# A four-layer Flamingo-style kernel on eight cores: low halves moved between VectorE and GpSimd, split load waits, full-height operands, new instruction orders

## The chip, the cores and the metric

The kernel runs on one Trainium2 chip, on all 8 cores, as one program. Each core takes 8 of the 64 batches (512 rows of x) and holds its own copy of the weights; the cores exchange nothing. The time is the device time of one launch, in microseconds, of the slowest core. Lower is better.

## What is computed

Four residual layers over x (64 x 64 rows of 256), each gated by a tanh of a scalar:

```python
x = x + tanh(g_xattn[0]) * attn0(layernorm(x), ctx, ctx)         # 32 query heads, 8 kv heads of 8, keys and values are ctx
x = x + tanh(g_ffn[0])   * bitffn(layernorm(x))                  # BitLinear: x rounded to 8 bits, w to -1, 0, 1; silu(gate) * val
x = x + tanh(g_xattn[1]) * latent_attn(layernorm(x), ctx)        # 16 heads, low-rank q and kv, rope on ctx
x = x + tanh(g_ffn[1])   * moe(layernorm(x))                     # 8 experts of 176, the best 2, softmax of their scores

q_r = einsum('bshq,hqr->bhsr', (x @ Wq.T) through w_kc_q, W_qr)  # latent_attn: the products of its weights
k_r = einsum('bld,hdr->bhlr', kv_rope, W_kr)
attn = softmax(einsum('bhsr,bhlr->bhsl', q_r, k_r)); out = (attn @ kv_rope through w_kc_kv) @ Wo.T
```

## The kernel before, in words

A core handles its 512 rows as four tiles t = 0..3 of 128 rows. Four stages follow one another for each tile: `a_` (first attention), `f_` (the BitLinear layer), `l_` (latent attention), `e_` (experts). The stages of different tiles overlap. Beside them run the weight products of the latent attention, in four groups g of four heads: `u_product`, `v_product`, `a_product` (which makes wA) and `b_product` (which makes wB).

The order of the work on each engine is written out by hand. `in_order` (lines 70 to 79) takes pairs of a function and its position numbers, one for each tile or group, and issues the calls in the order of the numbers. Each engine runs its list strictly in that order; a step that waits for a semaphore holds everything behind it on that engine. There are five lists: GpSimd (POOL), ScalarE (ACT), TensorE (PE), VectorE (DVE), and the plain sequence of transfers on SyncE (SP).

Precision comes from splitting: a value is kept as a 16-bit high half and a 16-bit low half, and a product is three matmuls. The high half is a copy on ScalarE, the low half is "value minus high half" on another engine. So the latent attention has, for each tile t and half b: `l_exps` (exp, then the high half, ACT L807 and L812), `l_plow` (low half, DVE L1664), `l_weighted` (PE), `l_context` (DVE L1695), `l_chigh` (ACT L830), `l_clow` (DVE L1704), `l_outp` (PE L1279). The experts have for each tile and chunk c: `e_hid` (PE L1338), `e_silu` (ACT), `e_scale` (DVE L1760), `e_high` (ACT), `e_low` (DVE L1771), `e_outp` (PE L1381). The low halves of the expert weights w1 and w2 are made on GpSimd in two steps: a scaling in place (L467, L478) and a subtraction (L472, L483).

Softmax sums of the latent attention: `l_sums` (L1231) counts with 32 matmuls into 16 rows of a bank, `l_rsum` on VectorE makes the reciprocal and its two halves in rows 0 to 15 and 32 to 47 (L1674, L1681, L1684), `l_recips` (L1246) spreads them to all 128 rows.

Several matmuls have fewer than 128 rows of operands: the bias product of `f_prod` has 6 (L1113), the maxima in `l_scores` 16 (L1218), `l_recips` 48 (L1246), `e_spread` 24 (L1360). Their neighbours in program order have 128.

The latent weights are loaded by `head_weights(g)` on SyncE, seven transfers on one semaphore; `u_product` waits for all seven (`pe.wait_ge(m_ld[p], 112 * (g // 2 + 1))`). The expert weights are loaded after group 3 is finished, and `w1_high` (L696) waits for both of their transfers on ScalarE.

## Time and profile before

| | us |
|---|---|
| time, median of 3 runs (lowest to highest) | 203.15 (202.50 to 203.26) |
| the profiled execution, its own time | 204.24 |
| its span on the slowest core (core 2) | 202.2 |
| spans of all eight cores | 192.0 to 202.2 |
| TensorE busy | 173.7 |
| VectorE busy | 149.5 |
| ScalarE busy | 112.7 |
| GpSimd busy | 95.0 |
| transfers | 17.07 MB |

The profile is one execution, of its slowest core. Busy times overlap between engines. A busy TensorE is not TensorE at its peak: its matmuls take twice as long where its clock is granted at half, and the row PEclk tells that in tenths of full speed. Idle time of an engine counts only where that engine, or one that waits for it, is the one that sets the end.

### The profile page before, as it was taken

The page shows a single profiled execution, that of the slowest core. Times are in us where ns is not written, and L with a number is a line of the kernel's source. Part 1 is how long each engine was busy: PE and PEld are TensorE (multiplying, and loading weights), DVE is VectorE, ACT ScalarE, POOL GpSimd, SP SyncE. Part 2 cuts the span into 40 slices and gives each one's busy share as a digit, 9 for nine tenths or more (in the row PEclk, how much of TensorE's full clock was granted, in tenths as well). Part 3 has the DMA queues.
Part 4 walks back from the last instruction along what each step waited for, and adds up shares of the span by engine and source line. Part 5 has one row for each costly group of instructions (what it writes and reads, how often), then busy time and mean ns, then how long its engine had stood idle before and what let it go on. Part 6 is the DMA issues. An engine that isn't in the chain of part 4 may idle for free.

```text
span 202.2 us, 4415 instructions; the slowest of 8 cores (192.0 to 202.2 us)
## 1 busy us (share of the span) xinstructions
PE 173.7 (86%) x1655; PEld 117.0 (58%) x1658; DVE 149.5 (74%) x300; ACT 112.7 (56%) x219; POOL 95.0 (47%) x146
## 2 busy tenths in 40 slices
PE   7759995699799999999896569579969789999994
PEld 2214852385364325648674547346647669799883
DVE  3699369998952657979663995985899995795852
ACT  2324899579575235745766347424635177763930
POOL 6598789698641033452013962920244575032000
PEclk9995799979965579999999666957999969999999
DMA  5999999930650000000980000000000000001000
GB/s 83 313 307 346 308 303 286 256 92 3 178 187 3 0 0 0 3 0 2 294 275 8 0 0 3 0 3 0 2 3 0 3 2 3 0 21 34 3 26 26
DMA packets 6579, 17.07 MB, mean 84 GB/s; under 512 B 1952, under 2 KB 3360, under 8 KB 5920
## 3 DMA queue, kind: packets, MB, share of 16 engines
q1 hardware_dynamic: 6560, 16.81, 28.0%
q8 instruction: 13, 0.21, 0.4%
q14 instruction: 6, 0.05, 0.1%
HBM read 16.26 MB, written 0.52 MB: 83 GB/s over the span
## 4 chain that ended last, share of the span: by engine, by line
PE 53%; DVE 19%; DMA 9%; issue 7%; POOL 7%; ACT 2%; SPq 1%; DVEq 0%; ACTq 0%
PE bank L1381 7%; DMA arena<-in_w2T 7%; PE bank L1338 6%; PE bank L1112 5%; PE bank L1279 5%; PE bank L978 4%; PE bank L1113 3%; DMA kT<-in_kT 2%; POOL rcol L431 2%; DVE arena L1681 2%; PE bank L1360 2%; PE bank L1231 2%; PE bank L1263 2%; PE bank L1014 2%; PE bank L961 1%
## 5 line engine op out<-in xcount | busy, mean ns | idle before, releaser
L211 POOL TENSOR_TENSOR arena<-arena,half 128x1 f32<-128x1 f32 x16 | 9.4, 587 | 27.3 <-DVE arena L202 27.3
L1170 PE MATMUL bank<-arena,wA 128*128 128x128 f16 x192 | 14.9, 242 | 2.1 <-DVE arena L1655 2.0
L1338 PE MATMUL bank<-arena,w1T 128*128 128x128 f16 x264 | 16.1, 219 | 0.0
L1381 PE MATMUL bank<-w2T,arena 128*128 128x256 f16 x132 | 15.6, 273 | 0.0
L866 ACT ACTIVATE arena<-bank,late 128x128 f32<-128x128 f32 x44 | 12.5, 370 | 5.4 <-PE bank L1338 5.4
L1338 PEld LDWEIGHTS bank<-arena,w1T 128*128 128x128 f16 x264 | 15.3, 98 | 0.2
L1279 PE MATMUL bank<-wB,arena 128*128 128x256 f16 x96 | 14.3, 312 | 0.9 <-DVE arena L1704 0.8
L1170 PEld LDWEIGHTS bank<-arena,wA 128*128 128x128 f16 x192 | 13.3, 110 | 3.0 <-issue 2.7
L1381 PEld LDWEIGHTS bank<-w2T,arena 128*128 128x128 f16 x132 | 12.8, 98 | 1.5
L226 ACT ACTIVATE arena<-xs,arena 128x256 f32<-128x256 f32 x16 | 9.4, 595 | 6.9 <-POOL arena L213 6.8
L1279 PEld LDWEIGHTS bank<-wB,arena 128*128 128x128 f16 x96 | 10.2, 110 | 4.0 <-ACT arena L830 0.8
L1527 DVE TENSOR_REDUCE arena<-bank 128x8 f32<-128x512 f32 x16 | 10.6, 684 | 2.2 <-PE bank L1014 2.0
L1112 PE MATMUL bank<-wgv,arena 128*128 128x512 bf16 x29 | 11.3, 471 | 0.4 <-issue 0.4
L1664 DVE TENSOR_TENSOR arena<-arena 128x512 f16<-128x512 f32 x8 | 10.0, 1247 | 1.9 <-ACT arena L812 1.9
L1760 DVE SCALAR_TENSOR_TENSOR arena<-arena,bank 128x512 f32<-128x512 f32 (+1 forms) x12 | 7.3, 640 | 4.9 <-PE bank L1360 3.3
L1014 PE MATMUL bank<-arena 64*128 64x512 f16 x16 | 6.6, 428 | 5.0 <-DVE arena L1527 4.6
L467 POOL TENSOR_SCALAR arena<-arena 128x1408 f32<-128x1408 f32 x2 | 7.6, 3786 | 7.0 <-ACT w1T L696 7.0
L718 ACT ACTIVATE arena<-bank 128x512 f32<-128x512 f32 x16 | 8.9, 592 | 2.7 <-PE bank L1043 2.6
L1655 DVE SCALAR_TENSOR_TENSOR arena<-bank,arena 128x512 f16<-128x512 f32 x8 | 5.5, 688 | 6.4 <-ACT arena L790 6.4
L478 POOL TENSOR_SCALAR arena<-arena 128x1536 f32<-128x1536 f32 (+1 forms) x2 | 7.5, 3764 | 5.6 <-ACT w2T L701 5.6
L520 POOL TENSOR_SCALAR arena<-arena 128x1024 f32<-128x1024 f32 x4 | 4.5, 1120 | 11.2 <-DVE arena L1608 11.2
L830 ACT ACTIVATE arena<-arena 128x512 f16<-128x512 f32 x8 | 5.0, 627 | 8.4 <-DVE arena L1695 8.4
(208 smaller groups left out, 466.2 us busy)
## 6 DMA issues: line engine op xcount, KB each, us to landing
arena<-in_w SPq DMA_DIRECT2D x3, 1024.0 KB, 14.0
arena<-in_Wq SPq DMA_DIRECT2D x4, 512.0 KB, 7.4
arena<-in_Wo SPq DMA_DIRECT2D x4, 512.0 KB, 8.1
arena<-in_Cq SPq DMA_DIRECT2D x4, 384.0 KB, 7.2
arena<-in_w1T SPq DMA_DIRECT2D x1, 1408.0 KB, 8.0
arena<-in_w2T SPq DMA_DIRECT2D x1, 1408.0 KB, 13.4
halves<-in_halves SPq DMA_DIRECT2D x1, 960.0 KB, 20.9
arena<-in_Dq SPq DMA_DIRECT2D x4, 192.0 KB, 5.7
```

The source lines that it names most:

```text
L211: g.tensor_tensor(ln.rs[:, p, :], ln.ve[:, p, :], half[:, :], ALU.pow).then_inc(ln.rstd, 1)
L226: a.activation(dst, src, ACT.Identity, scale=ln.rs[:, p, :], bias=ln.sh[:, p, :]).then_inc(ln.xn, 1)
L718: a.activation(PT1[:, p, j], bank[4 + j % 2][:, :], ACT.Exp, scale=8.0 ** -0.5 / (S_Q * S_K)).then_inc(a_exp, 1)
L866: last = a.activation(sh4[:, p, j * P:(j + 1) * P], bank[HID4[(p + c) % 2]][:, (j - j0) * P:(j - j0 + 1) * P], ACT.Silu, bias=b1c[:, j:j + ...
L1014: pe.matmul(bank[MAX1[j % 2 if t < 2 else 0]][:, :], qA[0:64, p, b, 2 * gp:2 * gp + 2, :].rearrange("p g n -> p (g n)"), kA[0:64, p, b].re ...
L1112: pe.matmul(dst, xqT[:, p, c, :], wgv[:, c, cols], start=(c == 0), stop=False)
L1170: last = pe.matmul(bank[1][:, k * P:(k + 1) * P], wA[:, wp, c, pair * P:(pair + 1) * P], xT3[:, p, xp, c, :], start=(n == 0), stop=(n == 5))
L1279: last = pe.matmul(bank[7][:, 0:D], cT[:, p, cp, k, :], wB[:, wp, k, :], start=(k == 0 and n == 0), stop=(k == PAIRS1 - 1 and n == 2))
L1338: last = pe.matmul(bank[HID4[(p + c) % 2]][:, (j - j0) * P:(j - j0 + 1) * P], w1T[:, wp, k, j * P:(j + 1) * P], xT4[:, p, xp, k, :], start ...
L1381: last = pe.matmul(bank[6][:, 0:D], hs[:, p, hp, j * P:(j + 1) * P], w2T[:, wp, j, :], start=False, stop=(j == EB - 1 and n == 2))
L1527: v.tensor_reduce(mx1[:, p, gp, 8 * b:8 * b + 8], bank[MAX1[j % 2 if t < 2 else 0]][:, :].rearrange("p (k n) -> p k n", k=8), AX.X, ALU.ma ...
L1664: v.tensor_tensor(PT3[:, p, 1, b], PTf[:, b], PT3[:, p, 0, b], ALU.subtract).then_inc(l_pl, 1)
```

## The change

Six things are done together.

1. `head_weights` uses two semaphores. The transfers of Dq, Cq and ET come first, and `u_product` waits only for these (64); Wq, Ckv and Wo follow, and `a_product` waits for them (48). Group 0 is issued ahead of `tables` and `kTs`.
2. `l_plow`, `l_clow` and `e_low` move from VectorE to GpSimd, with the same operands.
3. The low halves of w1 and w2 become one fused instruction on VectorE instead of two on GpSimd; the semaphore w_sc goes.
4. Operands get 128 rows, padded with zeros: the bias product (rpart, rqT, bgv), the maxima (nm3), `l_recips` (rr3) and `e_spread` (cT16).
5. `l_sums` writes four groups of 32 rows, heads dealt over them, and `l_rsum` works on all 128 rows, with a column of -1 and 0 that makes the high and low halves in one tile. The sums go to columns 128 to 255 of the bank in which `l_maxT` uses columns 0 to 127, so `l_sums` of tile t now waits for `l_nmax` of tile t+1, and `l_maxT` for the reciprocal of two tiles before.
6. All four order lists are new. Among their differences: `a_trans` of tile 0 stands ahead of the 12 matmuls of `warm_up`; `rstd` of the second norm stands ahead of `bias_scale` and of the `b2` steps on GpSimd; `w1_high` stands behind `l_qevac(0)` of tile 2 and `l_nmax` of tile 1 on ScalarE; on GpSimd `e_low(1)` and `e_low(2)` of tile 1 stand behind `e_comb` of tile 3.

```diff
-                for dst, name in ((dq_in, "Dq"), (cq_in, "Cq"), (wq_in, "Wq"), (ckv_in, "Ckv"), (wo_in, "Wo")):
-                    sp.dma_start(dst[:, p], d[name][g]).then_inc(m_ld[p], 16)
+                sp.dma_start(dq_in[:, p], d["Dq"][g]).then_inc(m_ldu[p], 16)
+                sp.dma_start(cq_in[:, p], d["Cq"][g]).then_inc(m_ldu[p], 16)
                 for r in range(2):
-                    sp.dma_start(et_in[RR * r:RR * r + RR, p, :, r, :], d["ET"][g][:, r]).then_inc(m_ld[p], 16)
+                    sp.dma_start(et_in[RR * r:RR * r + RR, p, :, r, :], d["ET"][g][:, r]).then_inc(m_ldu[p], 16)
+                sp.dma_start(wq_in[:, p], d["Wq"][g]).then_inc(m_ldw[p], 16)
...
-                pe.wait_ge(m_ld[p], 112 * (g // 2 + 1))
+                pe.wait_ge(m_ldu[p], 64 * (g // 2 + 1))
...
+            def l_plow(b):
+
+                def f(t, p):
+                    g.wait_ge(l_ph, 2 * t + b + 1)
+                    g.tensor_tensor(PT3[:, p, 1, b], PTf[:, b], PT3[:, p, 0, b], ALU.subtract).then_inc(l_pl, 1)
+                return f
...
+            def w1_low(c, p):
+
+                v.wait_ge(w_hi, c + 1)
+                v.scalar_tensor_tensor(w1T[:, 1, c], w1f[:, c], S_W1, w1T[:, 0, c], ALU.mult, ALU.subtract).then_inc(w_lo, 1)
...
                 pe.wait_ge(l_pl, 2 * t + 2)
+                pe.wait_ge(l_nm, min(t + 2, TILES))
...
-                    for n, (k, pp) in enumerate((k, pp) for k in range(PAIRS1) for pp in range(2)):
-                        last = pe.matmul(bank[3][32:48, 64 * b:64 * b + 64], cnt[:, k, :], PT3[:, p, pp, b, 64 * k:64 * k + 64],
-                                         start=(n == 0), stop=(n == 2 * PAIRS1 - 1))
+                    for n, (kh, pp, kl) in enumerate((kh, pp, kl) for kh in range(2) for pp in range(2) for kl in range(4)):
+                        k = 4 * kh + kl
+                        last = pe.matmul(bank[3][32 * kl:32 * kl + 32, P + 64 * b:P + 64 * b + 64], cnt[:, k, :], PT3[:, p, pp, b, 64 * k:64 * k + 64],
+                                         start=(n < 4), stop=(n >= 12))
...
-                        v.tensor_scalar(rr3[0:16, p], rs3[:, p], S_R, None, ALU.mult).then_inc(l_rh, 1)
-                    else:
-                        v.wait_ge(l_rh, t + 1)
-                        v.scalar_tensor_tensor(rr3[32:48, p], rs3[:, p], S_R, rr3[0:16, p], ALU.mult, ALU.subtract).then_inc(l_rl, 1)
...
+                        v.tensor_scalar(rh3[:, p], rs3[:, p], S_R, lowrow, ALU.mult, ALU.mult).then_inc(l_rh, 1)
+                    else:
+                        v.wait_ge(l_rh, t + 1)
...
+                        v.scalar_tensor_tensor(rr3[:, p], rs3[:, p], S_R, rh3[:, p], ALU.mult, ALU.add).then_inc(l_rl, 1)
```

Parts of two order lists after the change (GpSimd first, then ScalarE), each function with its positions by tile:

```diff
+                (rstd(g, ln2), (23, 33, 34, 38)),
+                (bias_scale, (28,)),
+                (b2_parts, (52, 53, 76)),
+                (l_plow(0), (55, 58, 62, 65)),
+                (l_plow(1), (57, 59, 63, 66)),
+                (l_clow(0), (60, 64, 69, 72)),
+                (l_clow(1), (61, 67, 70, 73)),
+                (rstd(g, ln4), (68, 71, 74, 78)),
+                (e_comb, (75, 77, 83, 84)),
+                (e_low(0), (79, 82, 87, 90)),
+                (e_low(1), (80, 85, 88, 91)),
+                (e_low(2), (81, 86, 89, 92)))
...
+                (l_qevac(0), (79, 88, 93, 104)),
+                (l_nmax, (87, 94, 105, 113)),
+                (w1_high, (96, 107)),
```

## Rows read from the trace of the kernel before

**Rows 1.** The page, part 2: granted clock, and TensorE's busy tenths in 40 slices.

```profile
PE   7759995699799999999896569579969789999994
PEclk9995799979965579999999666957999969999999
```

**Rows 2.** Windows A:B: length, busy (count) of PE, PEld, DVE, ACT, POOL, clock, DMA.

```profile
56.00:93.00 37.00, 36.48 (x211) 18.82 (x215) 24.27 (x68) 19.49 (x38) 12.09 (x34) 0.77 0.07 24
120.00:163.00 43.00, 35.21 (x412) 25.08 (x413) 35.81 (x58) 20.27 (x35) 16.62 (x15) 0.86 0.01 2
163.00:202.00 39.00, 36.38 (x440) 31.55 (x438) 25.68 (x67) 21.86 (x68) 8.51 (x27) 0.96 0.05 15
```

**Rows 3.** Timeline of GpSimd (start, us, line, operation, shape, idle before), expert weights.

```profile
109.36 3.77 POOL L467 TENSOR_SCALAR arena<-arena 128x1408 f32<-128x1408 f32 x1 [7.01 <-ACT w1T L696]
...
125.30 7.49 POOL L478 TENSOR_SCALAR arena<-arena 128x1536 f32<-128x1536 f32 x2 [5.64 <-ACT w2T L701]
...
146.24 2.67 POOL L472 TENSOR_TENSOR w1T<-arena,w1T 128x1408 f16<-128x1408 f32 x1
...
155.42 2.90 POOL L483 TENSOR_TENSOR w2T<-arena,w2T 128x1536 f16<-128x1536 f32 x1
```

**Rows 4.** Timeline of VectorE, instructions that overlap GpSimd's long ones.

```profile
116.67 2.87 DVE L1664 TENSOR_TENSOR arena<-arena 128x512 f16<-128x512 f32 x1
...
129.49 2.99 DVE L1684 SCALAR_TENSOR_TENSOR arena<-arena 16x128 f16<-16x128 f32 x1
...
146.47 2.99 DVE L1664 TENSOR_TENSOR arena<-arena 128x512 f16<-128x512 f32 x1
...
155.48 2.92 DVE L1727 TENSOR_TENSOR arena<-arena 128x64 f32<-128x64 f32 x1
```

**Rows 5.** Groups of instructions by form: the same VectorE work undisturbed (mean ns).

```profile
L1704 DVE TENSOR_TENSOR arena<-arena 128x512 f16<-128x512 f32 x8 | 5.5, 683 | 0.0
```

**Rows 6.** Timeline of TensorE, latent attention, with the idle time before each.

```profile
116.13 0.39 PE L1246 MATMUL bank<-arena,halves 48*128 48x64 f16 x8 [2.12 <-issue]
...
120.29 2.72 PE L1170 MATMUL bank<-arena,wA 128*128 128x128 f16 x24 [1.86 <-DVE arena L1655]
...
126.01 1.55 PE L1170 MATMUL bank<-arena,wA 128*128 128x128 f16 x24
...
132.59 0.58 PE L1246 MATMUL bank<-arena,halves 48*128 48x64 f16 x8 [3.28 <-issue]
...
149.56 1.09 PE L1231 MATMUL bank<-arena,halves 128*16 128x64 f16 x32 [1.88 <-issue]
...
161.81 0.29 PE L1308 MATMUL bank<-gw,arena 128*128 128x8 f16 x6 [1.37 <-issue]
```

**Rows 7.** Timeline of ScalarE: the wait for the expert weights, and a maxima copy.

```profile
107.89 1.38 ACT L696 ACTIVATE w1T<-arena 128x1408 f16<-128x1408 f32 x1 [2.79 <-DMA arena<-in_w2T]
...
139.03 0.27 ACT L799 ACTIVATE arena<-bank 16x128 bf16<-16x128 f32 x1 [1.54 <-PE bank L1200]
```

**Rows 8.** Timeline of TensorE in the BitLinear layer: 128 rows, then 6, then 128.

```profile
87.09 0.61 PE L1112 MATMUL bank<-wgv,arena 128*128 128x512 bf16 x2
87.63 0.39 PE L1113 MATMUL bank<-bgv,arena 6*128 6x512 bf16 x1
87.94 0.61 PE L1112 MATMUL bank<-wgv,arena 128*128 128x512 bf16 x2
```

**Rows 9.** Timeline of GpSimd ahead of the BitLinear layer.

```profile
39.71 3.52 POOL L431 TENSOR_SCALAR rcol<-late,rgam 16x1 f32<-16x1 f32 x2
```

**Rows 10.** Timeline of ScalarE: the first normalisation of the second norm.

```profile
52.88 0.60 ACT L226 ACTIVATE arena<-xs,arena 128x256 f32<-128x256 f32 x1 [2.16 <-POOL arena L213]
```

**Rows 11.** Timeline of TensorE: the u product of group 1.

```profile
38.86 1.36 PE L961 MATMUL bank<-arena 96*64 96x128 f32 x16 [1.51 <-DMA arena<-in_ET]
```

**Rows 12.** Timeline of both engines: first product of the maxima, and its reduction.

```profile
9.31 0.39 PE L1014 MATMUL bank<-arena 64*128 64x512 f16 x1
...
12.86 1.89 DVE L1527 TENSOR_REDUCE arena<-bank 128x8 f32<-128x512 f32 x3
```

More of the change, by code:

```diff
@@ L309, in build @@
         xqT = m2.take([2, 2, P], BF16)
-        rpart = m2.take([2, 6], BF16)
         rres = m2.take([2, 2])
-        rqT = m2.take([2, P], BF16, rows=6)
+        rqT = m2.take([2, P], BF16)
         gh = m2.take([2, 4])
@@ L338, in build @@
         cres = m4.take([2, 2, 8])
-        cT16 = m4.take([2, P], BF16, rows=3 * GATES)
+        cT16 = m4.take([2, P], BF16)
         hs = m4.take([2, 2, EB * P], F16)
@@ new lines, in e_comb, with e_low @@
+                g.tensor_copy(cpart[:, p, 0:3, 16:24], cres[:, p, 1].unsqueeze(1).broadcast_to([P, 3, EXPERTS])).then_inc(e_cc, 1)
+            def e_low(c):
+                def f(t, p):
+                    part = slice(CHUNKS4[c][0] * P, CHUNKS4[c][1] * P)
+                    g.wait_ge(e_hh, 3 * t + c + 1)
+                    if t >= 2 and c == 0:
+                        g.wait_ge(e_y, 3 * t - 3)
+                    g.tensor_tensor(hs[:, p, 1, part], hf[:, p, part], hs[:, p, 0, part], ALU.subtract).then_inc(e_hs, 1)
+                return f
@@ L1418, in _ @@
-                (l_query(1), (119, 129, 139, 149)),
-                (l_pass1(0), (120, 127, 137, 148)),
-                (l_pass1(1), (122, 133, 142, 153)),
-                (l_maxT, (125, 135, 145, 157)),
-                (l_scores(0), (128, 138, 150, 160)),
-                (l_scores(1), (130, 141, 154, 163)),
-                (l_weighted(0), (132, 151, 165, 170)),
-                (l_sums, (136, 147, 159, 168)),
-                (l_recips(0), (140, 152, 162, 172)),
-                (l_recips(1), (143, 156, 164, 175)),
@@ new lines, in _ @@
+                (f_htrans, (100, 104, 115, 118)),
+                (f_outp, (103, 108, 117, 122)),
+                (l_trans, (113, 121, 126, 138)),
+                (l_query(0), (116, 124, 132, 144)),
+                (l_query(1), (119, 129, 137, 150)),
+                (l_pass1(0), (120, 128, 136, 148)),
+                (l_pass1(1), (123, 131, 141, 154)),
+                (l_maxT, (125, 133, 146, 157)),
+                (l_scores(0), (127, 140, 149, 158)),
+                (l_scores(1), (130, 143, 153, 161)),
@@ new lines, in _ @@
+                (l_weighted(0), (134, 155, 164, 173)),
+                (l_sums, (135, 147, 159, 165)),
+                (l_recips(0), (139, 152, 163, 171)),
+                (l_recips(1), (142, 156, 166, 175)),
+                (l_weighted(1), (145, 160, 167, 177)),
+                (l_outp(0), (151, 168, 174, 182)),
+                (l_outp(1), (162, 170, 176, 183)),
+                (e_trans, (169, 178, 187, 196)),
+                (e_score, (172, 181, 195, 203)),
+                (e_hid(0), (179, 185, 194, 206)),
@@ L1444, in _ @@
+                (e_hid(1), (180, 188, 201, 208)),
+                (e_hid(2), (184, 191, 205, 216)),
+                (e_combT, (186, 193, 207, 213)),
+                (e_spread(0), (189, 197, 209, 217)),
+                (e_spread(1), (190, 198, 211, 219)),
+                (e_spread(2), (192, 202, 212, 222)),
+                (e_outp(0), (199, 210, 218, 223)),
+                (e_outp(1), (200, 214, 220, 224)),
+                (e_outp(2), (204, 215, 221, 225)))
         @block.vector
@@ L1622, in l_zero @@
                 v.wait_ge(a_x, TILES)
[L1623 to L1624 removed]
+                v.memset(nm3[:, :, :].rearrange("p a n -> p (a n)"), 0.0).then_inc(l_z, 1)
             def l_keys_low(r, p):
@@ L1889, in constants @@
     late["rowsel"] = (r[:16, None] // 8 == np.arange(2)[None, :]).astype(f)
-    sel1 = np.zeros((16, PAIRS1, P), np.uint16)
-    cnt = np.zeros((P, PAIRS1, 16), np.uint16)
+    sel1 = np.zeros((P, PAIRS1, P), np.uint16)
+    selr = np.zeros((P, PAIRS1, P), np.uint16)
+    cnt = np.zeros((P, PAIRS1, 32), np.uint16)
     for pair in range(PAIRS1):
+        group, at = 32 * (pair % 4), 2 * (pair // 4)
         for k in range(2):
             sel1[2 * pair + k, pair, 64 * k:64 * k + 64] = 1
-            cnt[64 * k:64 * k + 64, pair, 2 * pair + k] = 1
+            for row in (at + k, at + k + 4):
+                selr[group + row, pair, 64 * k:64 * k + 64] = 1
+                cnt[64 * k:64 * k + 64, pair, row] = 1
+    cnt[0:64, 0:4, 8:] = 1
+    late["lowrow"] = np.where((r % 32 >= 4) & (r % 32 < 8), -1.0, 0.0).astype(np.float32)[:, None]
     unit = np.arange(EB * P) // EH
```

458 lines of the change are left out of this document (209 added, 249 removed).

## The prediction

> **What bounds the kernel now.** I began with the page's clock row and TensorE's busy tenths [rows 1]. TensorE is busy in nearly every slice, so it is the first suspect, but two kinds of slices stand out: some with a busy share of 5 to 7 tenths, and some with a granted clock of 5 to 7 tenths. The windows sort them by stage [rows 2]. In the BitLinear stage (56 to 93 us) TensorE is busy 36.48 of 37.00 us at a granted clock of 0.77: it is the bound, part of it at the lower of its two levels (1.2 GHz, the other being 2.4). In the last stage (163 to 202) it is busy 36.38 of 39.00 at 0.96: bound, little to win. In the latent attention (120 to 163) it is busy 35.21 of 43.00 at 0.86, and VectorE as long, 35.81: here TensorE waits. The timeline tells for what. Five of its gaps, 2.12, 1.86, 3.28, 1.88 and 1.37 us, come to 10.5 us [rows 6]. At the same moments VectorE works on instructions of 2.87, 2.99, 2.99 and 2.92 us [rows 4], though the same kind of work on the same shape takes 0.68 us undisturbed [rows 5], and one of the four has 16 rows of 128 elements only. They end about where a long GpSimd instruction ends: 129.49 + 2.99 = 132.48 beside 125.30 + 7.49 = 132.79, 146.47 + 2.99 = 149.46 beside 146.24 + 2.67 = 148.91, 155.48 + 2.92 = 158.40 beside 155.42 + 2.90 = 158.32 [rows 3, 4]. So the bound of this stage is VectorE held up by GpSimd's expert weights, with TensorE waiting behind it. All four have operands in the arena (SBUF) only.
>
> **The change part by part**, against the profiled execution: span 202.2, its own time 204.24, which is 1.1 over the median of 203.15.
>
> *Expert low halves to VectorE, other low halves to GpSimd (parts 2 and 3).* Two scalings of 3.77 and a pair of 7.49, and four subtractions of some 2.7 leave GpSimd: 25.7 us [rows 3]. VectorE gets four fused instructions with 1408, 1408, 1536 and 1280 elements; at 0.683 us for 512 [rows 5] they are at most 7.5 us. It gives away 16 low halves of 512 (0.68 each), and of the experts' twelve eight of 512 and four of 384: about 18.5 us, without what they were stretched. GpSimd pays for one 512 x 2.90 / 1536 = 0.97 us, so 26 us in all: its load stays, in pieces of 1 us instead of 3 to 4. The gaps of rows 6 don't vanish: each hides a chain (sum, reciprocal, two halves) that takes time anyway. I leave 0.7 us for each, as of an ordinary VectorE instruction, and take 10.5 - 3.5 = **7.0 us** off; bounds 0 and 10.5. What comes back: VectorE's SBUF-only instructions can now meet a GpSimd piece of up to 0.97 us. The two reciprocal halves of a tile are on TensorE's path; half a piece for each of four tiles gives **+2.0**, bounds 0 and +8 (both halves, always a full piece).
>
> *Clock in the same stage.* After the gap of 1.86 us 24 matmuls took 2.72 us, later the same 24 took 1.55 [rows 6]. The window's 0.86 means that 0.28 of 43 us, 12 us, ran at 1.2 GHz, which costs 6 us of 2.4 GHz work [rows 2]. The gaps of rows 6 come before such stretches. With fewer and shorter gaps I take half back, **3.0 us**; bounds 0 and 6. Of the 8.5 us that the 0.77 costs in the BitLinear stage by the same rule I take nothing: TensorE is dense there before and after, and why this core is low is not seen from here; bounds -4 and +2.
>
> *`w1_high` later.* ScalarE sat 2.79 us at 105 to 108 for the expert weights, with copies for TensorE queued behind it [rows 7]. Two of these, `l_qevac(0)` of tile 2 and `l_nmax` of tile 1, now go first; `l_qevac(1)`, `l_tevac` and the revacs still stand behind. **1.0 us**, bounds 0 and 2.8.
>
> *Operands of 128 rows (part 4).* Two matmuls of 512 columns and the 6-row one repeat every 87.94 - 87.09 = 0.85 us [rows 8]. The pair itself leaves no seam, but the 6-row one starts only when the pair is over, and the next pair when it is over. One 512-column matmul at the higher level is 512 / 2.4 GHz = 0.213 us, three are 0.64: 0.2 us too much, 16 times, 3.2 us in a stage in which TensorE is the bound. I take 3.0. `l_scores` (8), `l_recips` (8) and `e_spread` (12) have seams of the same kind; the nearest price is again 0.2, so 5.6 us, and as the first two sit in a stage with idle TensorE I take 2.0. Together **5.0 us**, bounds 0 and 8.8. Zeros in the added rows cost no columns.
>
> *Sums in four groups (part 5).* The 32 matmuls take 1.09 us [rows 6], four tiles 4.4. Dealt over four column groups they may overlap: **1.0 us**, bounds 0 and 3. But the sums now wait for the maxima of the next tile, and in the new TensorE list `l_maxT` of tile 2 stands right ahead of `l_sums` of tile 1. TensorE then waits for a ScalarE copy of 0.27 us and whatever is ahead of it; queued behind the wait are `l_sums`, `l_pass1` and `l_scores`. Three such places at 0.5 us: **+1.5**, upper bound 3 x 1.54, the wait of rows 7 the other way round, = 4.6.
>
> *Orders and waits ahead of the BitLinear stage (parts 1 and 6).* TensorE waited 1.51 us for the last transfer of group 1's weights [rows 11], and ET, now third, was the last. ScalarE waited 2.16 us for GpSimd's first `rstd` of the second norm [rows 10], which stood behind the bias chain, of which two instructions on a single element took 3.52 us [rows 9], and the b2 steps; it now stands ahead of all of these. Against it: the 12 warm-up matmuls now follow `a_trans` of tile 0, at some 7.5 us, and `l_keys` gets its tables behind group 0. Before, the first maxima product started at 9.31 and its reduction at 12.86, so there is slack of 3.5 us [rows 12]; 13 matmuls of 512 columns at 1.2 GHz are 13 x 0.427 = 5.5 us, so about 1.5 us of the delay shows. 1.5 + 2.16 - 1.5 makes **2.0 us**; bounds 6 off (all these waits and the GpSimd chain of 3.52) and 2 more.
>
> *Experts.* `e_low` costs 0.97 where it cost 0.68, TensorE is busy 36.38 of 39.00 [rows 2] with matmuls of other tiles: nothing, bounds -1 and +3. If that cover is gone, 0.3 us a time.
>
> Sum: -7.0 + 2.0 - 3.0 - 1.0 - 5.0 - 1.0 + 1.5 - 2.0 = -15.5, from 204.2 to 188.7; with the 1.1 between profile and median, 187.6. I say **188 us**. What is late next is TensorE itself in every stage.
>
> **Rivals.** *The two engines only change places (chance 0.19).* The pieces on GpSimd hold up VectorE as often as the long ones did, and the gaps and the cold clock stay. For it: the victims of rows 4 show that any SBUF-only instruction waits to the end of a GpSimd one, and GpSimd's load stays at about 95 us. Against it: a stretch can be no longer than a piece, 0.97 instead of 3. Without the 7.0 - 2.0 and the 3.0 it is 188 + 8 = 196. The Trainium skill, on "Perfetto Trace Analysis", section "Optimizing Scalar/DVE Operations", says that GpSimd and VectorE share a read port, "so offloading operations between those two might not help"; by that rule it would be this rival, and the trace agrees as to the waiting, not as to its length for short pieces.
>
> *GpSimd becomes the last link; slower (chance 0.10).* All 28 low halves now stand in one strict queue with `rstd` and `e_comb`. Between exp and `l_weighted`, between `l_context` and `l_outp`, and between `e_scale` and `e_outp` TensorE must wait for them; `e_low(1)` of tile 1 even stands behind `e_comb` of tile 3, which needs that tile's routing. If a low half shows with a fraction of its time, the gain is gone at 15.5 / 28 = 0.55 us each; if each shows with 0.97 and the clock gain of 3 goes too, it is 188 + 27 + 3 = 218, and half way, 0.7 each, 188 + 20 = 208. Against it: between these points TensorE has the steps of other tiles, and it was busy 35.21 and 36.38 us in these two windows [rows 2].
>
> *The loads and the seams don't bind (0.11).* The split wait, the new heads of the lists and the 128-row operands do nothing, because the steps in front wait for something else: 188 + 2 + 5 = 195. TensorE's full windows speak against it for the seams.
>
> *TensorE stays at the higher level (0.12).* The other half of the 6 us and 4 us of the BitLinear stage: 188 - 7 = 181, or a little less.
>
> **How the numbers follow.** Forecast as summed, 183 to 193: 0.46. The remaining 0.02 is no change for causes not seen. The likeliest gives 188. 0.5% is about 1.0 us, what a measurement of this kernel can tell from no change. Of the rival at 196 some falls near 203: its upper bound is 196 + 6 (the +8 instead of +2). So faster 0.83, same 0.06, slower 0.11. The range takes in 181 and 196 with their bounds: **178 to 201**; outside are the slower rival and the tails.
>
> **What would show it.** After the change VectorE has no instruction of 2.9 us in the latent attention, its stretched ones are 1 to 1.3 us; VectorE's busy time falls from 149.5 to about 130, GpSimd stays near 95. `f_prod` repeats every 0.65 us instead of 0.85. TensorE's gaps over 1 us between 108 and 163 go from 10.5 us to under 5, and the clock there rises over 0.9. Behind each `l_maxT` TensorE has a new gap of about half a microsecond. The first maxima product starts at 13 to 14 us, yet the BitLinear stage begins earlier than before by some 2 us. The forecast is wrong if TensorE's longest waits are for GpSimd's low halves, or if the gaps are there under another name.

## The result, and the profile after

The changed kernel takes 167.88 us (167.17 to 169.59) against 203.2 us (202.5 to 203.4) of before beside it: a ratio of 0.825, interval 0.821 to 0.830. I had said 188 us and a range from 178 to 201. The direction was right, the size was missed by 20 us. A program on all cores has a fast state and a slow one, in which the cores of a die show a lower granted clock and the time is some per cent longer: the profile of before (204.24 us) and part of the executions behind its 204.8 to 205.3 us in the later sessions are slow, while its fast ones there take 201.3 to 204.8 us.

The page of the kernel after (its slowest core, span 165.6 us): busy time, then the slices and TensorE's granted clock, which answer to [rows 1].

```profile
PE 150.1 (91%) x1658; PEld 108.9 (66%) x1658; DVE 117.2 (71%) x275; ACT 112.8 (68%) x219; POOL 98.8 (60%) x168
...
PE   0589999499999999999999999989899999999983
...
PEclk9999999955589999999999999999999999999999
```

TensorE is the bound nearly everywhere, and one dent of the clock is left, at 33 to 46 us. To see where 36.6 us of span went I cut both slowest cores at the same three places: the first BitLinear product, the first latent query product, and the last output product of the latent attention. Windows of before (length, busy and count of PE, PEld, DVE, ACT, POOL, granted clock, DMA share, GB/s):

```profile
0.00:62.48 62.48, 50.82 (x334) 30.42 (x335) 46.99 (x96) 39.05 (x64) 48.02 (x76) 0.87 0.74 216
62.48:89.65 27.17, 26.96 (x136) 11.39 (x138) 18.42 (x47) 14.08 (x26) 8.84 (x21) 0.79 0.00 1
89.65:167.08 77.43, 63.58 (x774) 46.70 (x774) 62.09 (x103) 40.27 (x72) 32.07 (x24) 0.87 0.12 39
167.08:202.20 35.12, 32.30 (x417) 28.48 (x413) 21.98 (x56) 19.35 (x59) 6.03 (x25) 1.00 0.05 16
```

The same of after:

```profile
0.00:59.30 59.30, 49.85 (x334) 28.91 (x335) 40.50 (x86) 38.00 (x60) 38.48 (x58) 0.88 0.68 210
59.30:79.59 20.29, 20.29 (x158) 12.68 (x158) 18.61 (x53) 14.88 (x27) 13.84 (x34) 1.00 0.14 51
79.59:131.89 52.30, 49.39 (x760) 38.72 (x758) 40.92 (x94) 40.46 (x74) 27.71 (x37) 1.00 0.17 57
131.89:165.60 33.71, 30.54 (x416) 28.54 (x413) 17.20 (x45) 19.48 (x60) 18.75 (x40) 1.00 0.05 18
```

Each window splits in three: TensorE's idle time is length less busy; what the clock costs is length times (1 - clock), as in the prediction; the rest is work at full clock.

| us, before -> after | idle | clock | rest | stage |
|---|---|---|---|---|
| first attention | 11.7 -> 9.4 | 8.1 -> 7.1 | 42.7 -> 42.8 | 62.5 -> 59.3 |
| BitLinear layer | 0.2 -> 0 | 5.7 -> 0 | 21.3 -> 20.3 | 27.2 -> 20.3 |
| latent attention | 13.9 -> 2.9 | 10.1 -> 0 | 53.4 -> 49.4 | 77.4 -> 52.3 |
| experts | 2.8 -> 3.2 | 0 -> 0 | 32.3 -> 30.5 | 35.1 -> 33.7 |
| sum | -13.1 | -16.8 | -6.7 | -36.6 |

The clock column also counts the time in which TensorE stood idle at 1.2 GHz: 3.8 us in before's latent attention, so that 8.4 of the 10.1 us fall on work. The split is that of one core of each kernel. By the same rule over the whole span, the clock costs 13.6 to 25.5 us on the eight cores of before and 1.7 to 6.8 us on those of after, so the loss is smaller on every core. By stage it moves: before's BitLinear layer takes 27.2 to 27.3 us on two cores, 24.7 on two, and 22.3 to 22.5 at full clock on four.

The gaps of [rows 6] have become these (TensorE's timeline, last column the idle time ahead and its releaser), and 24 products that took 2.72 us now take 1.54:

```profile
93.10 1.54 PE L1196 MATMUL bank<-arena,wA 128*128 128x128 f16 x24 [0.39 <-DVE arena L1685]
...
95.73 0.42 PE L1263 MATMUL bank<-arena,halves 128*32 128x64 f16 x32 [0.34 <-ACT arena L824]
...
103.84 0.42 PE L1263 MATMUL bank<-arena,halves 128*32 128x64 f16 x32 [0.57 <-POOL arena L636]
```

The BitLinear products [rows 8] repeat every 75.86 - 75.21 = 0.65 us instead of 0.85:

```profile
75.21 0.59 PE L1138 MATMUL bank<-wgv,arena 128*128 128x512 bf16 x2
75.64 0.38 PE L1139 MATMUL bank<-bgv,arena 128*128 128x512 bf16 x1
75.86 0.59 PE L1138 MATMUL bank<-wgv,arena 128*128 128x512 bf16 x2
```

And where long GpSimd work stood [rows 3], GpSimd has pieces (timeline of GpSimd, then of VectorE). The first piece is stretched from 1.09 us, the length of an undisturbed one, to 2.06: it ends at 110.63, 0.94 us after VectorE's 1.75 us instruction is over (109.69). The wait goes both ways.

```profile
108.57 2.06 POOL L636 TENSOR_TENSOR arena<-arena 128x512 f16<-128x512 f32 x1 [2.78 <-ACT arena L837]
110.81 1.09 POOL L636 TENSOR_TENSOR arena<-arena 128x512 f16<-128x512 f32 x1 [0.17 <-ACT arena L837]
```

```profile
107.94 1.75 DVE L1792 SCALAR_TENSOR_TENSOR w2T<-arena,w2T 128x1536 f16<-128x1536 f32 x1
```

### The profile page after: what moved, and what is told of

The parts are those of the page before. It is cut to its first block, busy times and chain, and to the rows that moved or that the text cites. A ratio compares the mean times of both kernels' runs of the same rounds, so it can differ in the third digit from the quotient of the medians.

```text
span 165.6 us, 4426 instructions; the slowest of 8 cores (161.6 to 165.6 us)
## 1 busy us (share of the span) xinstructions
PE 150.1 (91%) x1658; PEld 108.9 (66%) x1658; DVE 117.2 (71%) x275; ACT 112.8 (68%) x219; POOL 98.8 (60%) x168
## 4 chain that ended last, share of the span: by engine, by line
PE 73%; DMA 10%; DVE 7%; ACT 4%; issue 3%; SPq 1%; POOL 1%; DVEq 0%; ACTq 0%
PE bank L1369 9%; PE bank L1412 9%; DMA arena<-in_w2T 8%; PE bank L1310 6%; PE bank L1004 4%; PE bank L1138 4%; PE bank L1086 4%; PE bank L1040 3%; PE bank L1067 3%; PE bank L986 3%; DMA kT<-in_kT 3%; PE bank L1069 3%; PE bank L1014 2%; PE bank L1294 2%; PE bank L1139 2%
## 5 line engine op out<-in xcount | busy, mean ns | idle before, releaser
L636 POOL TENSOR_TENSOR arena<-arena 128x512 f16<-128x512 f32 x8 | 10.2, 1275 | 14.7 <-ACT arena L837 14.7
L215 POOL TENSOR_TENSOR arena<-arena,half 128x1 f32<-128x1 f32 x16 | 8.9, 558 | 13.6 <-DVE arena L204 13.6
L230 ACT ACTIVATE arena<-xs,arena 128x256 f32<-128x256 f32 x16 | 9.6, 600 | 10.1 <-POOL arena L217 9.8
L1412 PE MATMUL bank<-w2T,arena 128*128 128x256 f16 x132 | 15.5, 272 | 0.0
L620 POOL TENSOR_TENSOR arena<-arena 128x512 f16<-128x512 f32 (+1 forms) x12 | 12.0, 1014 | 5.8 <-ACT arena L903 3.2
L1196 PE MATMUL bank<-arena,wA 128*128 128x128 f16 x192 | 12.4, 220 | 0.4 <-DVE arena L1685 0.4
L1196 PEld LDWEIGHTS bank<-arena,wA 128*128 128x128 f16 x192 | 11.1, 98 | 0.8 <-issue 0.5
L1310 PE MATMUL bank<-wB,arena 128*128 128x256 f16 x96 | 11.6, 272 | 0.0
L628 POOL TENSOR_TENSOR arena<-arena 128x512 f16<-128x512 f32 x8 | 8.7, 1090 | 4.7 <-ACT arena L855 4.7
L1310 PEld LDWEIGHTS bank<-wB,arena 128*128 128x128 f16 x96 | 9.1, 97 | 1.5 <-issue 0.3
L903 ACT ACTIVATE arena<-arena 128x512 f16<-128x512 f32 (+1 forms) x12 | 7.0, 605 | 4.1 <-DVE arena L1774 4.1
L1138 PE MATMUL bank<-wgv,arena 128*128 128x512 bf16 x32 | 9.5, 380 | 0.0
L1067 PE MATMUL bank<-arena 128*128 128x256 f16 x32 | 9.4, 316 | 0.1
L1069 PE MATMUL bank<-arena 80*128 80x256 f16 x32 | 9.3, 314 | 0.0
```

The lines of the kernel that those rows point to most:

```text
L620: g.tensor_tensor(hs[:, p, 1, part], hf[:, p, part], hs[:, p, 0, part], ALU.subtract).then_inc(e_hs, 1)
L636: g.tensor_tensor(PT3[:, p, 1, b], PTf[:, b], PT3[:, p, 0, b], ALU.subtract).then_inc(l_pl, 1)
L1067: pe.matmul(dst, kA[:, p, b, 2 * pair:2 * pair + 2, :].rearrange("p k n -> p (k n)"), qA[:, p, b].rearrange("p g n -> p (g n)"), start=Tru ...
L1069: last = pe.matmul(dst, kB[0:80, p, b, 2 * pair:2 * pair + 2, :].rearrange("p k n -> p (k n)"), qB[0:80, p, b].rearrange("p g n -> p (g n) ...
L1138: pe.matmul(dst, xqT[:, p, c, :], wgv[:, c, cols], start=(c == 0), stop=False)
L1196: last = pe.matmul(bank[1][:, k * P:(k + 1) * P], wA[:, wp, c, pair * P:(pair + 1) * P], xT3[:, p, xp, c, :], start=(n == 0), stop=(n == 5))
```

## The experiments

All were run beside the kernel before, which took 204.8 to 205.3 us (medians) in these sessions. Stages are given as first attention / BitLinear layer (called ternary network in some expectations) / latent attention / experts, on the slowest core.

### What GpSimd's long operations cost

**e1**: before, with the expert weights' low halves alone changed.

```diff
-                g.tensor_scalar(w1f[:, c], w1f[:, c], S_W1, None, ALU.mult).then_inc(w_sc, 1)
...
-                g.tensor_tensor(w1T[:, 1, c], w1f[:, c], w1T[:, 0, c], ALU.subtract).then_inc(w_lo, 1)
...
+                v.scalar_tensor_tensor(w1T[:, 1, c], w1f[:, c], S_W1, w1T[:, 0, c], ALU.mult, ALU.subtract).then_inc(w_lo, 1)
```

> The kernel before with one part of the change: the low halves of w1 and w2 are four fused instructions on VectorE instead of eight on GpSimd, everything else and all orders as before. Theory L (the long GpSimd instructions and the low clock behind them are the cost of the latent attention stage): the five gaps of 10.5 us go down to some 3 and half or more of the cold time comes back, so 203 falls to 184 to 190, and no VectorE instruction of 2.9 us is left there. Rival O (the new orders made the gain): VectorE only gets the 7.5 us on top, the gaps stay under another name, 200 to 205.

Measured: 190.06 us (187.18 to 191.25), stages 64.6 / 26.8 / 61.8 / 35.0. Four VectorE instructions of 1.5 to 1.75 us take 15 us off, nearly all of it in the latent attention, which takes 59.5 to 61.8 us on every core instead of 72 to 77; its idle time falls from 13.9 to 4.5 us and the clock's loss from 10.1 to 1.9 on core 2, the slowest in both.

**e5**: e1, with GpSimd's long work put back on data nobody waits for.

```diff
+                part = dwgv[:, 0:1408]
+                g.tensor_scalar(part, part, 1.0, None, ALU.mult).then_inc(w_sc, 1)
...
+                g.tensor_tensor(dlow[:, 0:1408], dwgv[:, 0:1408], dlow[:, 0:1408], ALU.subtract).then_inc(w_dl, 1)
```

> The kernel of the first experiment (before, with the low halves of the expert weights fused on VectorE: 190.1 us) and, on GpSimd at the places of the old code, the same eight long operations with the same waits ahead of them, but on the ternary weights that nobody needs any more, so that no other engine ever waits for them. Nothing of the output changes. Theory (GpSimd's long operations hold VectorE up while both work, by sharing its access to the memory): the latent attention goes from some 61 us back to 72 to 77, VectorE's operations of 0.7 us show 2.8 to 3.0 us again beside them, and the time is 200 to 205 us. Rival (what cost time was the order of GpSimd's work and who waited for it, so that the gain came from what stood behind those operations on GpSimd): GpSimd's queue is as full as before, but if only rstd waits behind them, the time is 190 to 194 us and no short VectorE operation is stretched.

Measured: 210.22 us (204.0 to 211.3), above the expected range, the latent attention 77.9 to 80.7 us on all eight cores. VectorE now has the fused instructions and the waits beside GpSimd. GpSimd and VectorE of core 3:

```profile
104.59 2.85 POOL L482 TENSOR_TENSOR wow<-wgv,wow 128x1408 f16<-128x1408 f32 x1
107.62 4.91 POOL L475 TENSOR_SCALAR wgv<-wgv 128x1408 f32<-128x1408 f32 x1 [0.19 <-POOL wow L482]
...
142.73 2.85 POOL L482 TENSOR_TENSOR wow<-wgv,wow 128x1408 f16<-128x1408 f32 x1
```

```profile
104.95 3.97 DVE L1795 SCALAR_TENSOR_TENSOR w1T<-arena,w1T 128x1408 f16<-128x1408 f32 x1
108.94 3.07 DVE L1697 SCALAR_TENSOR_TENSOR arena<-arena 16x128 f16<-16x128 f32 x1
...
142.80 3.33 DVE L1717 TENSOR_TENSOR arena<-arena 128x512 f16<-128x512 f32 x1 [0.16 <-ACT arena L843]
```

The fused instruction of 1.61 us takes 3.97 and starts in effect when GpSimd's is over (104.59 + 2.85 = 107.44, and 1.5 us more); one on 16x128 takes 3.07 instead of 0.28 and ends half a microsecond ahead of GpSimd's; one of 128x512 takes 3.33 instead of 0.68 beside the 2.85 us from 142.73. Other data, so the contention is for the access to SBUF and not for a buffer. Nor is it what stands behind the long work in GpSimd's queue: on this core TensorE sits 7.14 us up to 112.11, when that 3.07 us half of a reciprocal is done (112.01), and ahead of the transpose that needs GpSimd's `rstd` of the fourth norm it sits 0.30 us. Two VectorE instructions held up in a row, the fused one and this half, may also be why the time is above that of before. The Trainium skill, on "SBUF — State Buffer", section "SBUF: two separate sides", calls what the two engines contend for an exclusive lock on a port pair, held for the whole instruction, which on VectorE's side concerns instructions with two inputs in SBUF and some fast modes. The victims above bear out the two inputs. In before two instructions with a single input in SBUF (`TENSOR_SCALAR` on 16x128) were stretched too, from 0.21 to 1.71 and 1.55 us, while one with an input in PSUM took its ordinary 0.42 us at 113.23, beside a GpSimd instruction from 113.21 on.

**e11**: after, with the old two-step low halves on GpSimd, in the new orders.

> The kernel after with the expert weights' low halves back on GpSimd in two steps, among its low halves of l, in the new orders. Theory (long GpSimd operations hold VectorE up wherever they stand, fifth experiment: 78 us of latent attention instead of 60): the latent attention goes from 52.3 to 63 to 70 us, VectorE operations of 0.7 us beside them show 2 to 3 us or more, and the time is 178 to 187 us. Rival (in the new order VectorE has slack, with 71% busy, and TensorE at 91% covers it): 168 to 172 us.

Measured: 188.02 us, stages 60.0 / 20.3 / 65.0 / 39.4. The latent attention is as long as the theory had it, the time 1 us above its range, and the reason is another. From the latent attention on no VectorE instruction takes over 1.14 us; a few short ones are stretched by up to 0.9 us, as one of 128x64 from 0.21 to 1.12. The time sits in TensorE's waits for low halves that stand behind the long work in GpSimd's queue:

```profile
107.43 0.42 PE L1288 MATMUL bank<-arena,halves 128*32 128x64 f16 x32 [3.48 <-POOL arena L657]
...
127.93 0.62 PE L1288 MATMUL bank<-arena,halves 128*32 128x64 f16 x32 [4.64 <-issue]
```

So the fusion is worth 15 us in the old kernel, by the lock, and 20 us in the new one, mostly by the queue. GpSimd's pieces and its long work were tried together at one set of places only.

### What the move to GpSimd and the orders are worth

**e2**: the functions of after, the four order lists of before.

> The kernel after with the four order lists of before; the steps that changed engine stand where their inputs are ready in that order. Theory L: parts 1 to 5 hold most of the gain, 176 to 182, orders 8 to 14 us. Rival O: the orders hold most of it, 188 or more. Rival N (orders are worth nothing): 168 to 171.

Measured: 192.91 us, stages 69.5 / 21.4 / 62.5 / 36.5: the time of rival O, 188 or more. How much of it are the orders is taken apart by the next four.

**e4**: after, with the low halves of l and e on VectorE, placed by eye.

> The kernel after with l_plow, l_clow and e_low back on VectorE at the places that its order leaves for them. Theory L says that moving them was not the point: VectorE is busy 117 of 166 us and gets 18 us, each is 0.3 us shorter there than on GpSimd: 167 to 172. Rival V (VectorE load was the bound beside the lock): 176 or more.

Measured: 189.14 us; latent attention 67.7 to 69.8 us, with gaps of 1.10 to 3.79 us. VectorE was busy 133 us, so it wasn't full; my places were late.

**e13**: the same, each low half placed where VectorE stands in the trace of after when its input is there.

```diff
-                (l_plow(0), (127.5, 136.5, 150.7, 160.3)),
-                (l_plow(1), (131.5, 141.7, 152.3, 160.6)),
+                (l_plow(0), (129.5, 139.5, 149.5, 155.5)),
+                (l_plow(1), (131.5, 141.5, 151.5, 156.5)),
```

> The kernel after with the low halves of l and e on VectorE (28 operations of 0.55 to 0.69 us instead of 1.09 us on GpSimd), each placed where VectorE stands in the trace of the kernel after when its input is there; orders else unchanged. Theory (the move takes 18 us of work off VectorE, which is the engine that TensorE waits for in the latent attention once its clock is full): VectorE busy 135 us, gaps of TensorE of 0.7 to 1.5 us at some of the steps, latent attention 56 to 60 us and experts 35 us, so 173 to 179 us. Rival (with the orders made for it, the low halves fit on VectorE as well, as each takes 0.4 us less there and nobody waits across two engines): 166 to 170 us. The difference to the fourth experiment (189.1) is in either case what a bad place in the order costs.

Measured: 173.08 us (172.75 to 173.90), stages 59.2 / 20.3 / 57.4 / 34.3. Same instructions on the same engines as e4, 16 us apart by their places in one list. What is left of TensorE's gaps over 1 us is for VectorE:

```profile
112.90 0.28 PE L1195 MATMUL bank<-early,arena 128*16 128x128 f32 x1 [1.50 <-DVE arena L1638]
...
122.83 0.82 PE L1261 MATMUL bank<-arena,vbd 128*128 128x512 f16 x3 [1.66 <-DVE arena L1685]
```

**e8**: functions of after, but low halves on VectorE, in the old orders. **e18**: the same with the old order of transfers.

```diff
-            head_weights(0)
             sp.dma_start(tables[:, :], d["tables"]).then_inc(ld_tables, 16)
             sp.dma_start(kTs[:, :, :], d["kTs"]).then_inc(ld_kTs, 16)
+            head_weights(0)
```

> Before's four orders and all low halves on VectorE at their old places, with the rest of the change: expert low halves fused, 128-row operands, sums in four row groups, split wait. Beside the first experiment (190.1 us) this adds the operands and sums alone. By my sum: operands 5.0 to 6.0 (third experiment: 6.0) and sums 1 to 3, so 181 to 184.5 us. Rival (the second experiment, 192.9 us, shows that these new functions stand badly in the old order, or that the operands' gain sits in gaps there): 187 to 192 us, with the ternary network at 20 us but the other stages as in the first experiment. If this comes out under 185, the move of the latent low halves to GpSimd costs time in the old order and pays only with the new one.

> The kernel of the eighth experiment (old orders, all low halves on VectorE, the rest of the change: 184.8 us) with tables and kTs transferred ahead of the first group of head weights, as before. Theory (its first stage of 65 to 69 us, against 61 to 65 in the first experiment, comes from GpSimd's wait of 5.1 us for the tables, behind which rstd stands): the first stage is back at 61 to 65 us, the time 181 to 183 us, and the new orders with the move to GpSimd are then worth 13 to 15 us. Rival (the loss of the first stage is another part of the change, for instance the memset of the bias rows or the sums): 184 to 185.5 us.

Measured: 184.83 and 181.30 us, stages 68.3 / 21.1 / 61.0 / 33.2 and 64.8 / 21.3 / 58.3 / 33.1. In the old list GpSimd's `l_keys` waits for the tables, with `rstd` behind it (e8, timeline of GpSimd):

```profile
16.06 1.26 POOL L561 TENSOR_TENSOR arena<-kT,tables 128x512 f32<-128x512 f32 x1 [5.10 <-DMA tables<-in_tables]
17.27 0.55 POOL L215 TENSOR_TENSOR arena<-arena,half 128x1 f32<-128x1 f32 x1
```

In e8 TensorE also waits 3.05 us ahead of one step of the sums for ScalarE's copy of the next tile's maxima (`l_nmax`), the wait that part 5 brings; in after the longest of this kind is 0.50.

The chain of medians is then: fusion 205 -> 190.1; operands, sums and the few rest 190.1 -> 181.3; orders with the transfers that belong to them 181.3 -> 173.1; the move to GpSimd 173.1 -> 168.5 (after beside e13 on the same chip). The executions behind the second to fourth of these figures spread over 187.2 to 191.3, 177.9 to 182.6 and 172.8 to 173.9 us, so the orders are worth some 5 to 8 us. In the old order the same move costs 8.1 us (184.8 -> 192.9): in e2 TensorE waits 1.30 and 2.10 us for GpSimd's `l_plow` and 2.69 us for its `e_low`. But these pieces were given places in the old list once, by eye, and e4 and e13 show what places alone can do; whether better ones would turn the sign was not tried.

### Loads

**e7**: after, one wait for all seven transfers. **e12**: after, `tables` and `kTs` ahead of group 0.

> The kernel after, with the first product of each head-weight group waiting for all seven transfers again instead of for the four that it reads. My step gave this split at most 1 us of the gain. Theory: 168 to 169.5 us, the added time in the first stage only, in the wait ahead of the first group's product; groups 1 to 3 unchanged. Rival (the split is a large part of the gain, as the loads come last in the full queue of the first 26 us): over 171 us.

> The kernel after with tables and kTs transferred ahead of the first group of head weights, as before; all else new. What the second experiment showed (GpSimd waits 6.1 us for tables in the old order of its work) says that transfer order and the order of the work belong together. Theory: the first group's product, which reads the head weights at some 20 us, comes 1 to 3 us later, other work of the first stage stands behind it, and the time is 168.5 to 171 us. Rival (the first stage isn't bound by the loads but by the chain over VectorE and ScalarE): 167.5 to 168.5 us.

Measured: 168.01 and 168.61 us, neither to be told from after (167.9, and 168.5 in e15). In the new order of work neither edit shows in the time; for e12 the theory began at 168.5 and the rival ended there, so it doesn't tell them apart.

### Operands and sums

**e3**: after, with the added rows cut off again in three places.

```diff
-                    pe.matmul(dst, rqT[:, p], bgv[:, cols], start=False, stop=True).then_inc(made, 1)
+                    pe.matmul(dst, rqT[0:6, p], bgv[0:6, cols], start=False, stop=True).then_inc(made, 1)
```

> The kernel after with narrow operands again in three places by slices of the same tiles: the bias product 6 rows, the maxima in l_scores 16, e_spread 24; the result is the same. Theory S (seams on the path): 16 + 8 + 12 seams of 0.2 us come back, 7.2 us, so 168 becomes 174 to 176, as TensorE is now busy 91% of the span. Rival (slack hides them): 168 to 170.

Measured: 173.89 us, 6.0 more: BitLinear layer 23.6 (+3.3), latent attention 53.2 (+0.9), experts 35.3 (+1.6).

**e10, e14, e17**: the 32 products of a step of the sums; one group after another instead of in turn (e10), 24 of them 16 columns wide (w, e14), 24 of them to one row group (to, e17, which leaves out the right sums).

```diff
-for n, (kh, pp, kl) in enumerate((kh, pp, kl) for kh in range(2) for pp in range(2) for kl in range(4)):
+for n, (kl, kh, pp) in enumerate((kl, kh, pp) for kl in range(4) for kh in range(2) for pp in range(2)):
...
+w = 32 if n < 4 else 16
...
+to = kl if n < 4 else 0
```

> The kernel after with one loop changed: the 16 products of the sums of one half follow each other one row group after another (four in a row to the same 32 output rows) instead of taking the four groups in turn. Same products, same shapes. Theory (the four groups run beside each other, which is why 32 products begin and end within 0.35 us instead of the 1.09 us of before): a step of the sums takes 0.9 to 1.1 us again, four steps cost 2.5 to 3 us in the latent attention, and the time is 170 to 171.5 us. My prediction gave this edit 1.0 us. Rival (it is the shape of the operands that made them short, or the sums lie beside other waits): 168 to 168.5 us.

> The kernel after with 24 of the 32 products of a step of the sums 16 columns wide instead of 32 (the first 8, which set all 32 rows, stay); the sums are the same. Theory (the width of the operand makes the difference, as a product with 16 of 32 columns can't run beside the next): a step takes 0.8 to 0.95 us instead of 0.42, four steps 1.7 to 2 us, time 169 to 170 us. Rival (it is that 32 products in a row added to the same rows before, and now at most 8 do): a step stays at 0.42 us and the time at 168.

> The kernel after with the sums' products sent to one row group, except the first four of each half (24 of the 32 products of a step go to output rows 0 to 31). The table of ones is filled so that every row stays finite, and the sums are not those of the reference: this kernel leaves out the right sums, the amount of work is the same. Theory (products to one group of rows follow each other, those to different groups overlap): a step takes 0.8 to 1.0 us instead of 0.42, as the old one took 1.1, and the time is 168.5 to 170.5 us. Rival (it is something else about the old step, for instance its 16 rows at 32 to 47): a step stays at 0.42 to 0.45 us and the time at 168.

One step in each, TensorE's timeline; first e10, then e14, then e17:

```profile
96.38 0.45 PE L1263 MATMUL bank<-arena,halves 128*32 128x64 f16 x32 [0.34 <-ACT arena L824]
```

```profile
96.10 0.42 PE L1264 MATMUL bank<-arena,halves 128*32 128x64 f16 x32 [0.33 <-ACT arena L824]
```

```profile
96.46 0.96 PE L1264 MATMUL bank<-arena,halves 128*32 128x64 f16 x32 [0.34 <-ACT arena L824]
```

Times 168.16, 168.92 and 170.36 us; the latent attention is longer in e17 only (54.0 to 54.9 us on its cores, 52.3 to 53.1 in after). Two theories of mine fell, the third stands: it is how the products are spread over groups of output rows. Four in a row to one group still overlap with the next ones; 24 in one group don't. The Trainium skill, on "TensorE: Matmul & The Clock Gate", section "Part 3: Packing small matmuls — row/col tiling", gives 2.38 times for three groups of 32 output rows; here 0.96 / 0.42 is 2.3 for four against mostly one.

### The clock

**e9**: before, with 14 products nobody reads in its two gaps at 54 to 56 us. **e6, e16**: after, with 15 in the three gaps at 30 to 33 us.

```diff
+            def filler(n, p):
+                for k in range(5):
+                    pe.matmul(bank[3][:, 256:512], khT[:, 0:2, :].rearrange("p b n -> p (b n)"),
+                              khT[:, 0:4, :].rearrange("p b n -> p (b n)"), start=True, stop=True)
...
+                (filler, (46.9, 47.9, 48.9)),
```

> The kernel before with 14 products of 128x256 that nobody reads, eight ahead of the step at 54.0 us and six ahead of the step at 56.1 us, in the two gaps (0.94 and 0.90 us) that end the first stage; nothing else. I had counted none of the clock's loss in the ternary network, since TensorE is dense in it (on the slowest core 5.7 us lost, from 57 to 73 us, rows 2). Theory: that loss is the tail of a fall that these two gaps bring about, so with them filled the granted clock stays at full level, the stage from the first expert product of the ternary network to the first latent product goes from 27.2 to some 22 us, the end of the first stage gains 2 to 3 us more, and the time is 194 to 197 us instead of 203 to 205. Rival (the ternary network draws the clock down by its own dense work): 202 to 205 us with the same 27 us.

Measured: 199.74 us (199.52 to 200.81), 5 less by the medians and 3 less than the two lowest of before's seven executions beside it (202.7 and 202.8), not the 8 I expected: the latent attention gained nothing and moves by core (72.6 to 78.1). But the BitLinear layer takes 22.3 to 22.5 us on all eight cores, where before has that on four. The record of before agrees: its cores 0, 2, 3 and 5, which lose 2.4 to 5.6 us there, have both gaps (0.94 to 2.70 us, then 0.90), while cores 1, 4, 6 and 7, which lose nothing, have at most 0.23 us in place of the first. Core 2 of before, then of e9:

```profile
50.00:56.00 6.00, 4.21 (x39) 2.19 (x36) 5.77 (x13) 3.84 (x7) 4.23 (x9) 1.00 0.57 169
56.00:64.00 8.00, 7.69 (x35) 4.97 (x36) 3.87 (x16) 4.12 (x11) 3.07 (x12) 0.54 0.33 107
64.00:73.00 9.00, 9.00 (x28) 2.70 (x27) 4.14 (x12) 3.42 (x6) 0.94 (x5) 0.50 0.00 0
```

```profile
50.00:56.00 6.00, 5.50 (x52) 3.49 (x48) 5.36 (x10) 3.10 (x6) 5.60 (x8) 1.00 0.11 9
56.00:64.00 8.00, 7.00 (x51) 4.18 (x50) 4.98 (x21) 6.97 (x14) 4.03 (x16) 1.00 0.69 228
64.00:73.00 9.00, 9.00 (x59) 3.79 (x59) 7.04 (x21) 5.60 (x11) 2.54 (x8) 1.00 0.00 0
```

TensorE is busy 9.00 of 9.00 us in both last windows, with 28 products at half clock and with 59 at full.

> The kernel after, with five products of 128x256 that nobody reads ahead of each of the three single-product steps at 30.8, 32.1 and 33.3 us, where TensorE stands for 0.79 to 0.87 us each and its granted clock falls to half right behind. Theory (the clock falls because TensorE had done little in that stretch; the products fill it at no cost to the path): the stage up to the first expert product of the ternary network loses at most 2 us to the clock instead of 5.2 to 7.1 on the slowest cores, and the time is 163 to 166 us, 1 to 3% below the kernel after. Rival (the clock falls for another reason, for instance because all eight cores draw power then): the loss stays at 5 to 7 us and the time at 167.5 to 169.

> The kernel after unchanged, for the comparison with e16 on the same chip: 167.5 to 168.5 us.

> The kernel of the sixth experiment again, with the kernel after beside it on the same chip: full clock in every stage on nearly all cores and 164.5 to 166.5 us, 1 to 2% below the kernel after. If the gain of the sixth experiment was chance, both are at 167.5 to 168.5 us.

Measured: 165.59 us, and on one chip 165.11 us (164.59 to 183.53, six of seven up to 165.85) beside 168.49 us of after (167.72 to 169.20): ratios to before of 0.813 (0.811 to 0.816) and 0.831 (0.827 to 0.835). It beats both kernels. Core 3 of after, then of e6:

```profile
30.00:34.00 4.00, 1.49 (x6) 0.47 (x7) 2.90 (x7) 4.00 (x5) 2.98 (x3) 0.91 0.87 269
34.00:46.00 12.00, 12.00 (x62) 6.56 (x60) 9.38 (x13) 7.68 (x14) 10.83 (x11) 0.50 0.61 182
```

```profile
30.00:34.00 4.00, 3.44 (x23) 1.64 (x22) 2.75 (x7) 4.00 (x5) 3.06 (x3) 1.00 1.01 263
34.00:46.00 12.00, 11.30 (x104) 7.19 (x100) 11.27 (x18) 11.70 (x18) 11.55 (x12) 1.00 0.72 197
```

## Why the prediction was wrong, point by point

The table above against my sum of -15.5. Work at full clock: -6.7, I had -6.0 (operands 5.0, sums 1.0). Idle time: -13.1, I had -6.5 (7.0, 1.0 and 2.0 off, 2.0 and 1.5 back). Clock: -16.8, I had -3.0. So 13.8 of the missing 21 us are the clock.

- **The clock, the step that failed.** The prediction took 3.0 us for it, and 16.8 came back. "Of the 8.5 us that the 0.77 costs in the BitLinear stage by the same rule I take nothing: TensorE is dense there before and after." Dense it is, but the clock falls with the end of the stage ahead, behind two gaps of 0.94 and 0.90 us at 54 to 56 us, and stays at 1.2 GHz until 73 us; with the gaps filled it doesn't (e9). The new orders have no such gaps there. In the latent attention I took back half of 6 us by a cut that no row supported, and from a window of 43 us (120 to 163), where the stage is 77.4 us long; the loss over all of it was 10.1 us, and all of it went. In e1 it goes together with the gaps, idle -9.4 and clock -8.2; no run fills the gaps of this stage alone. The rival "stays at the higher level" was this mechanism, priced at 7 and given 0.12.
- **The lock and the gaps.** The mechanism was right (e5), the size too small: I left 0.7 us for each gap and priced five of them, where the stage lost 11.0 us of idle time and after has no gap over 1 us in it. [rows 4] show four stretched instructions; VectorE had eight between 111 and 166 us, 16.5 us over their ordinary length. Three of the others:

```profile
111.50 1.71 DVE L1681 TENSOR_SCALAR arena<-arena 16x128 f16<-16x128 f32 x1
...
113.69 2.34 DVE L1684 SCALAR_TENSOR_TENSOR arena<-arena 16x128 f16<-16x128 f32 x1
...
163.68 1.89 DVE L1727 TENSOR_TENSOR arena<-arena 128x64 f32<-128x64 f32 x1
```

So VectorE's busy time fell from 149.5 to 117.2 us, not to 130. The +2.0 for VectorE meeting pieces isn't there: outside the fused ones and a pair shown as one of 1.14 us, no VectorE instruction takes over 0.96 us from the latent attention on, and the two halves of the reciprocal take 0.27 to 0.36 us each. The moved low halves were themselves instructions with two SBUF inputs; that short ones can still be stretched, e11 shows.

- **The sign of the move.** The prediction priced it only together with the fusion. It gains 4.6 us in the new orders (e13 to after on one chip), while in the old ones, at the one set of places tried, it loses 8.1, with TensorE waiting for low halves as the slower rival had it. What the Trainium skill says on "Perfetto Trace Analysis", section "Optimizing Scalar/DVE Operations", that such a move "might not help", is what e2 measured, and not what after did.
- **Operands.** 5.0 said for four kinds, 6.0 measured for three of them (e3 leaves `l_recips` wide), 3.3 of it in the BitLinear layer where I had 3.0.
- **Sums.** 1.0 said; four steps take TensorE 1.7 us instead of 4.6, so 2.9. I took a third of what overlap could give. The wait for the next tile's maxima was priced at 1.5; the gaps of L1263 come to 0.34, 0.57 and 0.37 us, which is 1.3, but the one of 0.57 ends with GpSimd's low half and not with the maxima.
- **Ahead of BitLinear.** -2.0 said, -3.2 measured on the slowest core (62.5 to 59.3), but the split wait is no part of it (e7). The first maxima product stands at 11.02 us, not at 13 to 14.
- **Experts.** Nothing said, 1.4 less, which the operands' 1.6 explain.
- **`w1_high`**. 1.0 said, not tried by itself. TensorE's wait for the copy behind it is 1.77 us in before, 1.71 in e1, where it had not moved, and gone in after.

What stays open: by which of the four lists the orders win their 5 to 8 us, and why cores with the same three gaps (0.79, 0.88 and 0.85 us within 0.01) lose from 1.7 to 6.8 us to the clock in the first stage of after.

## What to carry to other kernels

Gaps of one microsecond on TensorE can cost several more behind them, though not on every core: read the granted clock against the gaps ahead of it, price both, and fill a gap that can't be closed with products that nobody reads. Moving work between VectorE and GpSimd paid in short pieces and with an order made for it (4.6 us); the same move into the old order lost 8 us, and the same instructions in worse places lost 16. Before splitting products over row groups or trimming operands to the rows they need, look at what starts when: here full height (0.2 us a seam) and several groups were both faster.

## What the runs showed of the hardware that I had not expected

- Behind three gaps of only 0.79 to 0.87 us the granted clock fell to 1.2 GHz and stayed there through 12 us of full work (core 3 of after, 34 to 46 us); with 15 products of 128x256 in them it stayed at 2.4 GHz.
- GpSimd and VectorE hold each other up in both directions: a GpSimd piece of 1.09 us took 2.06 beside a VectorE instruction of 1.75 (after), a VectorE instruction of 0.21 took 1.12 beside GpSimd pieces (e11).
- Products of 64 columns to four groups of output rows run at 0.42 / 32 = 13 ns apiece, and at 0.45 / 32 = 14 with four in a row to one group; in one group it was 34 ns (1.09 / 32).
